# Two groups of input rows in one bank, k copied twice on GpSimd, and the first norms' two powers in one instruction

### Which function is being tuned?

```python
h = _L0_tok_ref(...)                       # embedding, 5 features per token
h = h + _L0_attn_ref(_layernorm(h), ...)   # landmark attention, 64 channels
h = h + _L0_ffn_ref(_layernorm(h), ...)

def _L0_ffn_ref(x, ...):                   # x is the LayerNorm's output
    h = _rmsnorm(x, ln1_w)
    q, k, v = h @ wq.T, h @ wk.T, h @ wv.T # 4 heads of q, 2 of k and v, 16 wide
    q = q * cos + _rotate_half(q) * sin
    k = k * cos + _rotate_half(k) * sin
    k, v = repeat(k, 2), repeat(v, 2)      # each k head serves two q heads
    att = softmax(causal(q @ k.T / 4))
    x = x + (att @ v) @ wo.T
    flat = _rmsnorm(x, ln2_w)
    ...                                    # router, top 2 of 8 experts, gated expert layers
    return x + out
```

### What does the change do?

Three parts, with the order of steps and the filler left as they were.

- Input rows: one product of 128 rows and 512 columns makes the rows of two groups in one bank, in place of one 64-row, 256-column product per group and bank. VectorE copies the first bank whole to SBUF and ScalarE the second, ahead of the loop over the steps, and every group is centred from SBUF. Before, group 0 was centred from its bank, and ScalarE copied a group's rows behind the squares.
- k: GpSimd makes both copies of k behind q, under q's semaphore. Before, VectorE made them.
- First norms: GpSimd makes both scalings of the sum of squares, and then one power over eight columns with one signal. Before, it made the power of row 1, signalled, and then did row 0.

The diff without the list of semaphore names:

```diff
--- before.py
+++ after.py
@@ -101,8 +101,8 @@
             ("ut0", 4, 1), ("gram", 5, 1), ("gT", 7, 1), ("gsum", 0, 1), ("z", 1, 1), ("scT", 2, 1),
             ("posT", 3, 1), ("landq", 4, 2)]
     uses += [(("logit", k), [0, 5, 6, 7][k], 1) for k in range(4)]
-    uses += [(("eqT", 0), 2, 1), (("eqT", 1), 3, 1), ("gb", 1, 1), ("a", 4, 1), ("ut1", 0, 1)]
-    uses += [(("h1", g), (5, 6, 2, 3)[g], 1) for g in range(NG)] + [("l1a", 7, 1)]
+    uses += [(("eqT", 0), 2, 1), (("eqT", 1), 3, 1), ("gb", 1, 1), ("a", 4, 1), ("ut1", 0, 1), (("h1", 0), 5, 1),
+             (("h1", 1), 6, 1), ("l1a", 7, 1)]
     for step, g in order:
         if step == "F0e":
             uses.append((("xt", g), 0, 1))
@@ -710,16 +710,17 @@
                 t = norm_turn[n, g]
                 pool.wait_ge(s.nss_ok, t)
                 eps = EPS_RMS if n == 1 else EPS_LN
-                row = 1 if n == 0 else 0
-                scale, shift = ((1.0 + EPS_RMS) / C, EPS_LN * EPS_RMS) if n == 0 else (1.0 / C, eps)
-                pool.tensor_scalar(nve[n][g][:, row], nss[n][g], scale, shift, ALU.mult, ALU.add).then_inc(s.nve_ok, 1)
+                ins = pool.tensor_scalar(nve[n][g][:, 0], nss[n][g], 1.0 / C, eps, ALU.mult, ALU.add)
+                if n == 0:
+
+                    ins = pool.tensor_scalar(nve[n][g][:, 1], nss[n][g], (1.0 + EPS_RMS) / C, EPS_LN * EPS_RMS, ALU.mult,
+                                             ALU.add)
+                ins.then_inc(s.nve_ok, 1)
                 pool.wait_ge(s.nve_ok, t)
-                pool.tensor_tensor(ninv[n][g][:, row], nve[n][g][:, row], half_neg[:, 0:GT], ALU.pow).then_inc(s.ninv_ok, 1)
-                if n == 0:
-
-                    pool.tensor_scalar(nve[n][g][:, 0], nss[n][g], 1.0 / C, eps, ALU.mult, ALU.add).then_inc(s.nrow_ok, 1)
-                    pool.wait_ge(s.nrow_ok, 2 * g + 1)
-                    pool.tensor_tensor(ninv[n][g][:, 0], nve[n][g][:, 0], half_neg[:, 0:GT], ALU.pow).then_inc(s.nrow_ok, 1)
+                k = 2 if n == 0 else 1
+                pool.tensor_tensor(ninv[n][g][:, 0:k].rearrange("p a b -> p (a b)"),
+                                   nve[n][g][:, 0:k].rearrange("p a b -> p (a b)"),
+                                   half_neg[:, 0:k * GT], ALU.pow).then_inc(s.ninv_ok, 1)
 
 
             for step, g in ORDER:
@@ -731,12 +732,15 @@
                     if g >= 2:
 
                         wait_full(pool, ("q2T", g - 2))
-                    pool.tensor_tensor(q_pad[g % 2][:, :, :, 0:HD], rope1[g][:, :, 0:NH], rope2[g][:, :, 0:NH],
-                                       ALU.add).then_inc(s.qkpad_ok, 1)
+                    pool.tensor_tensor(q_pad[g % 2][:, :, :, 0:HD], rope1[g][:, :, 0:NH], rope2[g][:, :, 0:NH], ALU.add)
+                    for r in range(2):
+                        ins = pool.tensor_tensor(k_pad[g % 2][:, :, :, r, 0:HD], rope1[g][:, :, NH:6], rope2[g][:, :, NH:6],
+                                                 ALU.add)
+                    ins.then_inc(s.qkpad_ok, 1)
                 elif step == "F0c":
 
                     pool.wait_ge(s.ncen_ok, centre_turn[0, g])
-                    pool.wait_ge(s.nrow_ok, 2 * g + 2)
+                    pool.wait_ge(s.ninv_ok, norm_turn[0, g])
                     pool.tensor_tensor(x2[g], ncen[0][g], bc(ninv[0][g][:, 0], C), ALU.mult).then_inc(s.x2_ok, 1)
                     if g == 2:
                         pool.wait_ge(s.b3_in, 48)
@@ -763,7 +767,6 @@
                 elif step == "F3c":
                     inverse_root(1, g)
 
-                    wait_read(pool, ("h1", g))
                     pool.tensor_tensor(grp(h12, g), grp(h1, g), xres[g], ALU.add).then_inc(s.h12_ok, 1)
                 elif step == "M0":
                     c = g - 1
@@ -870,10 +873,10 @@
                 read(copy(eq_T[:, 4 * k:4 * k + 4].rearrange("p a b -> p (a b)"), at(("eqT", k))[:]), ("eqT", k))
             wait_full(act, "ut1")
             read(copy(feats_T1[:].rearrange("p a b -> p (a b)"), at("ut1")[:, 0:2 * P]), "ut1")
-            def keep_input(g):
-
-                wait_full(act, ("h1", g))
-                read(copy(grp(h1, g).rearrange("p a b -> p (a b)"), at(("h1", g))[:, 0:GT * C]), ("h1", g))
+            wait_full(act, ("h1", 1))
+            read(copy(h1[:, 8:16].rearrange("p a b -> p (a b)"), at(("h1", 1))[:]), ("h1", 1))
+            wait_full(act, "l1a")
+            read(copy(l1a[:], at("l1a")[:, 0:C]), "l1a")
 
             def squares(n, g):
                 if n == 1:
@@ -906,13 +909,6 @@
             for step, g in ORDER:
                 if step == "F0a":
                     squares(0, g)
-                    if g == 0:
-                        keep_input(0)
-                    if g < NG - 1:
-                        keep_input(g + 1)
-                    else:
-                        wait_full(act, "l1a")
-                        read(copy(l1a[:], at("l1a")[:, 0:C]), "l1a")
                 elif step == "F0c":
                     hi_part(0, g)
                 elif step == "F0e":
@@ -1179,6 +1175,8 @@
             dve.memset(feats[:, :, 13:14], 1.0).then_inc(s.attended, 1)
             dve.wait_ge(s.ew_hi, 1)
             tt(ew_l[:], mix_w[:, 0:32 + NE1 * C], ew_h[:].bitcast(F32), ALU.subtract).then_inc(s.ew_lo, 1)
+            wait_full(dve, ("h1", 0))
+            read(dve.tensor_copy(h1[:, 0:8].rearrange("p a b -> p (a b)"), at(("h1", 0))[:]), ("h1", 0))
 
             def centre(n, g, src):
 
@@ -1282,12 +1280,9 @@
 
             for step, g in ORDER:
                 if step == "F0a":
-                    if g == 0:
-                        wait_full(dve, ("h1", 0))
-                        centre(0, 0, at(("h1", 0))[:, 0:GT * C].rearrange("p (t c) -> p t c", t=GT))
-                    else:
-                        wait_read(dve, ("h1", g))
-                        centre(0, g, grp(h1, g))
+                    if g % 2 == 0:
+                        wait_read(dve, ("h1", g // 2))
+                    centre(0, g, grp(h1, g))
                 elif step == "F0b":
                     sum_squares(0, g)
                 elif step == "F0c":
@@ -1305,19 +1300,9 @@
                     if g >= 2:
 
                         dve.wait_ge(s.qkpad_ok, g - 1)
-                        dve.wait_ge(s.kpad_ok, g - 1)
                     tt(rope1[g], qk, cos, ALU.mult)
                     tt(rope2[g][:, :, :, 0:hh], qk[:, :, :, hh:HD], sin[:, :, :, 0:hh], ALU.mult)
                     read(tt(rope2[g][:, :, :, hh:HD], qk[:, :, :, 0:hh], sin[:, :, :, hh:HD], ALU.mult), ("qkv", g))
-                    wait_read(dve, ("qkv", g))
-                    if g == 0:
-                        dve.wait_ge(s.k_one, 6)
-                    if g >= 2:
-
-                        wait_full(dve, ("kT", g - 2))
-                    for r in range(2):
-                        ins = tt(k_pad[g % 2][:, :, :, r, 0:HD], rope1[g][:, :, NH:6], rope2[g][:, :, NH:6], ALU.add)
-                    ins.then_inc(s.kpad_ok, 1)
                 elif step == "F1b":
                     wait_full(dve, ("qT", g))
                     if g >= 2:
@@ -1551,12 +1536,9 @@
             written(ins, "ut1")
             keep_busy(("h1", 0), FILL.get(("h1", 0), 0))
             wait_read(pe, "ut1")
-            for g in range(NG):
-                wait_free(pe, ("h1", g))
-                rows = slice(C * (g % 2), C * (g % 2) + C)
-                cols = slice(GT * C * (g % 2), GT * C * (g % 2) + GT * C)
-                written(mm(at(("h1", g))[:, 0:GT * C], feats_T1[rows, g // 2],
-                           w16_blk[rows].rearrange("p a b -> p (a b)")[:, cols]), ("h1", g))
+            for k in range(2):
+                wait_free(pe, ("h1", k))
+                written(mm(at(("h1", k))[:], feats_T1[:, k], w16_blk[:].rearrange("p a b -> p (a b)")), ("h1", k))
 
             wait_free(pe, "l1a")
             written(mm(at("l1a")[:, 0:C], attp("l1wq"), attp("l1wk")), "l1a")
@@ -1610,7 +1592,6 @@
                     written(ins, ("qkv", g))
                 elif step == "F1b":
                     pe.wait_ge(s.qkpad_ok, g + 1)
-                    pe.wait_ge(s.kpad_ok, g + 1)
                     if g == 0:
                         pe.wait_ge(s.k_one, 6)
                     for key, src in ((("qT", g), q_pad[g % 2][:].rearrange("p t h d -> p t (h d)")),
```

More of the change, by code:

```diff
@@ L511, in tower_program @@
                  "score_ok topk chosen_ok count_ok place_ok lmax_ok eexp lsum_ok linv_ok g5k_ok attended "
-                 "nsum_ok ncen_ok nsq_ok nss_ok nve_ok ninv_ok nrow_ok xs_ok xhi_ok xlo_ok x2_ok "
-                 "wo_zero wo_in v_one k_one quarters qkpad_ok kpad_ok qmax_ok sinv_ok "
+                 "nsum_ok ncen_ok nsq_ok nss_ok nve_ok ninv_ok xs_ok xhi_ok xlo_ok x2_ok "
+                 "wo_zero wo_in v_one k_one quarters qkpad_ok qmax_ok sinv_ok "
                  "router0 router1 route_exp0 route_exp1 hid_ok gw_ok w2_ok w2_sum acc1_ok h12_ok fold1_ok last_ok "
```

### What does the profiler show before the change?

How to read it: one execution, slowest core, us unless ns; L and a number is a source line. 1 busy time by engine, 2 the same in 40 slices (tenths; PEclk the granted TensorE clock), 3 DMA queues, 4 the chain that set the end, 5 groups by cost and what they waited for, 6 DMA issues and landing times.

```text
span 266.5 us, 4880 instructions
## 1 busy us (share of the span) xinstructions
PE 216.1 (81%) x1715; PEld 140.3 (53%) x1715; DVE 157.2 (59%) x416; ACT 118.8 (45%) x263; POOL 127.9 (48%) x209
## 2 busy tenths in 40 slices
PE   1667699895788788398987988999778879898995
PEld 1454356453576566285633655566444356555654
DVE  4755784576296753833489643644436547664595
ACT  3309151350426635243463347444282656474530
POOL 8076000885425122048756793998828722005440
PEclk9999999998999999659999999999999999999999
DMA  6900200000000000039533362445300000000012
GB/s 169 358 0 4 83 0 2 1 1 2 0 2 2 2 4 0 0 125 262 169 120 105 121 175 83 143 145 167 120 22 0 0 2 0 1 2 1 0 22 59
DMA packets 10995, 16.51 MB, mean 62 GB/s; under 512 B 3926, under 2 KB 4443, under 8 KB 10843
## 3 DMA queue, kind: packets, MB, share of 16 engines
q1 hardware_dynamic: 10670, 15.99, 19.7%
q10 hardware_dynamic: 301, 0.21, 0.3%
HBM read 15.60 MB, written 0.59 MB: 61 GB/s over the span
## 4 chain that ended last, share of the span: by engine, by line
PE 47%; DVE 29%; ACT 10%; issue 7%; POOL 5%; DMA 1%; DVEq 0%; ACTq 0%; POOLq 0%
PE bank L1440 41%; DVE arena L1371 3%; DVE smax L1331 3%; ACT later L971 2%; DVE arena L1064 2%; ACT arena L944 2%; ACT k_pad L995 2%; PE bank L1569 2%; DVE ynorm L1199 1%; POOL ninv L717 1%; DVE ncen L1188 1%; POOL inv L682 1%; POOL arena L775 1%; DMA tok_w<-tokw 1%; DVE x L1385 1%
## 5 line engine op out<-in xcount | busy, mean ns | idle before, releaser
L1371 DVE TENSOR_TENSOR arena<-bank,later 128x512 f32<-128x512 f32 x44 | 29.9, 690 | 31.6 <-ACT later L971 28.1
L775 POOL TENSOR_TENSOR arena<-arena,later 128x256 f32<-128x256 f32 x52 | 37.6, 754 | 12.5 <-DVE arena L1371 11.5
L1440 PE MATMUL bank<-xT,w_h 128*128 128x512 f32 x88 | 39.3, 447 | 3.6 <-ACT later L971 2.4
L715 POOL TENSOR_SCALAR nve<-nss 128x4 f32<-128x4 f32 x16 | 3.2, 201 | 70.6 <-DVE nss L1194 70.4
L1440 PE MATMUL bank<-xT,w_l 128*128 128x512 f32 x88 | 35.8, 407 | 0.0
L971 ACT ACTIVATE later<-bank 128x512 f32<-128x512 f32 x44 | 25.5, 595 | 18.7 <-PE bank L1440 18.4
L1440 PE MATMUL bank<-ident_b 128*128 128x512 bf16 x111 | 30.4, 403 | 1.0 <-DVE ynorm L1400 0.6
L775 POOL TENSOR_TENSOR arena<-arena,shared 128x256 f32<-128x256 f32 x36 | 26.0, 749 | 9.3 <-DVE arena L1371 9.3
L1440 PEld LDWEIGHTS bank<-xT,w_h 128*128 128x128 f32 x88 | 17.4, 198 | 15.5 <-issue 8.6
L1440 PE MATMUL bank<-arena,w_sb 128*64 128x256 f32 x176 | 24.3, 393 | 0.6 <-POOL arena L775 0.5
L1440 PEld LDWEIGHTS bank<-xT,w_l 128*128 128x128 f32 x88 | 17.3, 197 | 2.6
(11 more groups left out here) (315 smaller groups left out, 473.1 us busy)
## 6 DMA issues: line engine op xcount, KB each, us to landing
later<-route_weights SPq DMA_DIRECT2D x20, 256.0 KB, 3.6
shared<-route_weights SPq DMA_DIRECT2D x12, 256.0 KB
later<-w SPq DMA_DIRECT2D x1, 1408.0 KB, 7.8
arena<-x_row SPq DMA_DIRECT2D x4, 256.0 KB, 4.7
later<-route_weights SPq DMA_DIRECT2D x10, 84.0 KB
shared<-route_weights SPq DMA_DIRECT2D x10, 84.0 KB
mix_w<-mixw SPq DMA_DIRECT2D x1, 598.5 KB, 9.1
w_sb<-w SPq DMA_DIRECT2D x1, 512.0 KB, 3.4
```

Of the source, the lines that this page charges most:

```text
L775: ins = pool.tensor_tensor(hid[c % NHID][:, 256 * k:256 * k + 256], hid[c % NHID][:, 256 * k:256 * k + 256], wb[c % NWB][:, 256 * k:256 * ...
L1371: tt(hid[g % NHID], at(("u3", g))[:], gate[g % NGATE], ALU.mult).then_inc(s.hid_ok, 1)
L1440: return pe.matmul(o, l, r, start=start, stop=True, skip_group_check=True)
```

### What were the times without the change?

| | before |
|---|---|
| time, median of 3 runs | 270.92 us (270.83 to 271.81) |
| profiled execution, its own time | 268.27 us |
| its span in the trace | 266.5 us |
| TensorE (PE) busy | 216.1 us, 81% |
| VectorE (DVE) busy | 157.2 us, 59% |
| ScalarE (ACT) busy | 118.8 us, 45% |
| GpSimd (POOL) busy | 127.9 us, 48% |
| chain that ended last, by engine | PE 47%, DVE 29%, ACT 10%, issue 7%, POOL 5%, DMA 1% |

### What happened to the run time?

Slower: a run takes 0.73% more time than it did.

| | before | after |
|---|---|---|
| time, median | 270.85 us (20 runs, 268.42 to 274.19) | 273.5 us (20 runs, 270.31 to 278.01) |
| ratio to before, 95% interval | | 1.0073 (1.0037 to 1.0109) |
| profiled execution, its own time | 268.27 us | 276.35 us |
| its span | 266.5 us | 274.6 us |
| mean granted clock of the profiled execution | 0.973 | 0.932 |

The change makes the kernel slower by 0.73%, 2.0 us (1.0 to 3.0), worked out from the ratio and the median before.

What follows compares the result with a forecast made beforehand. Bound by a chain from norm to projection to attention, group by group, no engine full: 1.7 us at the first scores, less 0.5 at group 2, plus 0.2 for group 3's k, gives 1.4, so 272.3 us (270.4 to 273.8).

Steps and rivals of the forecast that it cites:

- the input rows: Head, on the path: the first norm waits 0.4 us more for a 512-column product and for a whole-bank copy like the 0.69 us one.
- the first scores: Group 0: qT moves by about 3 us, but TensorE has the next projection and filler there; counted 1.7 us late.
- The norm's power: Head: power over eight columns takes 1.65 us against 1.02 for four; with the second scaling ahead of it, 0.85 us.
- The rotation of group 0: Behind the first norm: group 0 reaches the rotation some 1.9 us late.
- the copy of qT: VectorE copies qT only behind its product, which waits for the third group's norm power; qT moves by about 3 us.
- the give-back at group 2: Group 2: k copies no longer ahead of the product holding up four exponentials; these start 1 us earlier, 0.5 us counted back.

### Why was the prediction right, and where it wasn't?

The time was forecast at 272.3 us, 1.4 us longer; it came out 2.0 us longer (1.0 to 3.0) by the ratio and at 273.5 us by the median. The direction was right, and the main cause is the one named: the changed instructions stand on the chain from the input rows to the first scores, and the delay they make there isn't given back. With TensorE's clock held up over this part by filler (products whose result nobody reads) in both kernels, group 0's row maxima came 1.36 us later and group 3's 1.70 us later, counted from the copy of the feature rows.

- The input rows were put at 1.1 us (0.4 for the wide product, 0.69 for the whole-bank copy). Measured at full clock: 1.16.
- The norm's power was put at 0.85 us, by a line between four and sixteen columns. Measured: 1.64 to 1.70 us for the power of eight columns as against 1.02 for four, 0.92 for the whole step with the second scaling.
- The rotation of group 0 was put 1.9 us late, the first scores 1.7. Measured 1.75 and 1.36. The scaled rows were 2.08 us late, but 0.33 of that was hidden, since in the kernel before filler had held up the transposes behind them. Then, freed of k, VectorE reaches the split of group 1 only 0.68 us late, and 0.4 us come back where 0.2 were counted. That the copy of qT has to wait for the third group's power happened as forecast (3.03 us of idle time on VectorE where it was 1.19, qT 2.94 us later where about 3 was put), and the filler in front of the scores hid nearly all of it: TensorE waited 0.49 us for qT where it had been idle for 0.42.
- The step that failed is the give-back at group 2. There the copies of k stood on VectorE ahead of a product that holds up four exponentials, and without them 0.5 us was to come back: "They start 1 us earlier, but the stacked transposes follow only after the later qT copy, so I count 0.5 us." The exponentials did start 0.75 us earlier, but the scores of the group wait for the later of two ways, and the other one had become longer: k, made behind q on GpSimd, ended later, qT was copied 0.47 us later and the transposes started 0.5 us later. Instead of -0.5 us the stretch gave +0.12, and with k moved alone the kernel took 270.96 us against 271.02 (ratio 0.9996, 0.994 to 1.0051), no gain that can be seen.
- The clock had no term in the sum. What it added to the 2.0 us can only be estimated. Among the fourteen runs of the changed kernel that the ratio counts, the time at half speed, 2 x (1 - clock) x span, is 22.0 us in the mean, among fifteen of the kernel before on another chip 19.8, and among these fifteen the span grows by 0.29 us for each of them, by a straight line: 0.6 us more. But the medians are alike, 20.5 us each. With all twenty and nineteen runs the medians are 24.0 and 21.0 us and the slope is 0.36: about 1 us. In single traces the clock's share is plain. With the norms changed alone the rotation was 0.8 us late, but TensorE ran 9 us at half speed behind the first scores where it had been 3, and the kernel took 274.14 us against 271.02.

Two terms off in opposite ways, the missing give-back and first scores 0.3 us less late than put, left a fixed delay of 1.7 us near the forecast 1.4. That the two partly cancelled is luck. The 1.7 us alone lie within the interval of the 2.0 us, so the twenty runs don't show that the clock took part in the result. The kernels with filler show that it can: with twelve filler products their medians are 2.9 us apart and with seventeen 3.5, where the delays that can be read are 1.6 and 1.7 us, and in the traces the rest of the distance lies in stretches at half speed that the other kernel's trace doesn't have.

What stays open is why the changed kernel runs more of its time at half speed. With seventeen filler products in two idle places the median clock was 0.962 in the changed kernel and 0.981 in the one before, ten runs each: that shows both that it does and that this filler doesn't mend it. TensorE's idle time behind the first scores has the same length in both kernels, so its length alone doesn't decide. A fall of the clock at 42 to 44 us stood in all four traces with the new input rows and without filler ahead of them, and in none of the four with the old ones; TensorE's instructions up to there are the same, and no run explains it. The one trace of the unchanged kernel is of an execution at a clock of 0.973, above its median of 0.961, so no trace shows where its usual execution runs at half speed.

### What carries over to other kernels?

A move that frees one engine gives time back only where the freed engine is the later of two ways that meet; follow the other way with the longer work put into it before counting a gain. Fusing two small instructions pays in busy time and costs latency when only the first half is waited for: give the half on the path its own signal. And where TensorE's clock differs from execution to execution, compare variants at equal granted clock, stretch by stretch from a common mark, before a difference of medians is put down to the change.

### What did the runs show of the hardware?

- GpSimd's power took 1.01 to 1.02 us for 4 columns, 1.64 to 1.70 for 8 and 2.92 for 16 (128 partitions), an estimated 0.4 us and 0.16 us for each column; one of 4 took 1.30 and one of 8 1.89. Two copies of k, 128 x 128 each, took GpSimd 0.86 to 1.06 us and VectorE 1.03.
- The same idle time of 3 us behind the scores was followed by 3 us at half speed in one execution, 9 in another and 13 in a third. Twelve filler products there took 1.3% off the kernel before (ratio 0.987, 0.9802 to 0.9938, four runs); with five more ahead of the input rows it was 0.7% (0.9929, 0.9889 to 0.9969, ten runs), as much as the change cost. The Trainium skill, "TensorE: Matmul & The Clock Gate", section "What's actually happening", has the clock at one of two levels and the number of slow products differing from run to run of the same kernel. The traces agree: windows show 1.00 or 0.50, and values between only where a change falls into the window.
- While GpSimd made q or the residual rows, some of VectorE's operations on two operands in SBUF took twice as long: in the kernel before with filler the scaled rows of group 3 took 0.83 us, 0.41 in the changed one with the same filler, and the split of group 1 took 0.84 us in the changed one. The Trainium skill, "SBUF — State Buffer", section "SBUF: two separate sides", says that VectorE and GpSimd share a pair of ports by an exclusive lock, and that who comes second waits. The doubled spans agree with a wait; no run took one of the two engines away to show it.
